# Criss-cross attention on eight cores: preparation of the value weights moved off GpSimd, four attention units turned on TensorE, and the scores of unit 25 moved behind the mixes of unit 23

### What is the reference?

```python
def _L0_conv_ref(x, wq, bq, wk, bk, wv, bv, gamma):   # x: (8, 512, 96, 96) f32
    q = jnp.einsum('bchw,oc->bohw', x, wq) + bq[None, :, None, None]   # 64 channels
    k = jnp.einsum('bchw,oc->bohw', x, wk) + bk[None, :, None, None]   # 64 channels
    v = jnp.einsum('bchw,oc->bohw', x, wv) + bv[None, :, None, None]   # 512 channels
    att_h = jax.nn.softmax(jnp.einsum('bchw,bcgw->bwhg', q, k), axis=-1)
    out_h = jnp.einsum('bcgw,bwhg->bchw', v, att_h)
    att_w = jax.nn.softmax(jnp.einsum('bchw,bchg->bhwg', q, k), axis=-1)
    out_w = jnp.einsum('bchg,bhwg->bchw', v, att_w)
    return gamma[0] * (out_h + out_w) + x
```

### Which lines change?

Five things change. (1) The loads of the value weights, which stood between the turned lines of loop step 20, stand two by two in steps 21 and 22. (2) ScalarE now scales and rounds a chunk in one instruction, VectorE makes the low half in one instruction from the raw chunk, and GpSimd has no part in it. (3) Units 22 to 25 are turned by four TensorE transposes into the unit's own score bank, and VectorE copies the bank out in one instruction; the identity for it is made by GpSimd. (4) The scores of unit 25 go from the head of step 23 to behind the mixes of unit 23, and VectorE's and ScalarE's parts of unit 25 go behind them: on VectorE the order at the end of the columns is now chunk 2 of the weights, the maximum of unit 25, chunk 3 of the weights, two `add_row`, `divide(25)`, two `add_row`, `turn(25)`; on ScalarE it is `exps(25)` with the staging of row unit 26 inside it, then the high half of chunk 3. (5) The staging of the first row unit is divided in its q and its k part, and both come earlier.

```diff
@@ -43,6 +43,7 @@
     SLOTS = 6
     TAIL = 4
     TERMS = 3
+    ON_PE = range(W // 4 - 2, W // 4 + 2)
     assert H == W and 2 * CQK == P and C % P == 0 and W % LINES == 0 and UP <= 512 and LINES == KT == 4
     x_blocks = x_grp.rearrange("(k p) g w j -> p k (g w j)", p=P)
@@ -63,18 +64,19 @@
         with ExitStack() as columns_only:
             wqk_hi = sb("wqk_hi", [P, KT, P], F32R, columns_only)
-            wqk_lo = sb("wqk_lo", [P, KT, P], F32R, columns_only)
             x_hi = sb("x_hi", [P, KT, UP], F32R, columns_only)
             x_lo = sb("x_lo", [P, KT, UP], F32R, columns_only)
             arrivals = sb("arrivals", [P, KT * C], F32, columns_only)
             probs_turned_odd = sb("probs_turned_odd", [L, LINES, L], F32, columns_only)
             x_turned_more = sb("x_turned_more", [L, TURNED - KEPT, C], F32, columns_only)
+            wqk_lo = sb("wqk_lo", [P, KT, P], F32R, columns_only)
         wv_hi = sb("wv_hi", [P, KT, C], F32R)
         wv_lo = sb("wv_lo", [P, KT, C], F32R)
         y_hi = sb("y_hi", [P, KT, UP], F32R)
         y_lo = sb("y_lo", [P, KT, UP], F32R)
-        sb("beyond_columns", [P, KT * C + UP + 2 * C - 2 * KT * UP])
+        beyond_columns = sb("beyond_columns", [P, KT * C + UP + 2 * C - 2 * KT * UP])
+        ident = beyond_columns[0:L, 0:L]
         wv_raw = arrivals[:, :].rearrange("p (k c) -> p k c", k=KT)
@@ -181,6 +183,7 @@
         pad_zeroed = sem("pad_zeroed")
         max_done, inv_done, probs_done, turn_done = (
             sem("max_done"), sem("inv_done"), sem("probs_done"), sem("turn_done"))
+        ident_ones, ident_made, turned_in_bank = sem("ident_ones"), sem("ident_made"), sem("turned_in_bank")
         column_staged, out_done = sem("column_staged"), sem("out_done")
         odd_y_out, y_out = sem("odd_y_out"), sem("y_out")
@@ -192,7 +195,7 @@
             return y_out, W // 2 + line - W + 1
-        wv_scaled, wv_lo_done = sem("wv_scaled"), sem("wv_lo_done")
+        wv_lo_done = sem("wv_lo_done")
         x_lo_done, y_lo_done = sem("x_lo_done"), sem("y_lo_done")
         def x_split(t, k):
@@ -278,8 +281,8 @@
                         load_x(t + AHEAD, j)
                     elif COLS - 2 <= t + AHEAD - 1 < COLS:
                         load_x(t + AHEAD - 1, j)
-                    if t == COLS - 4:
-                        load_wv(j)
+                    if COLS - 3 <= t < COLS - 1 and j >= LINES // 2:
+                        load_wv((t - (COLS - 3)) * 2 + j - LINES // 2)
             for line in range(COLS * LINES + TURNED, (COLS + 2) * LINES):
                 load_turned(line)
             for g in range(ROWS):
@@ -328,7 +331,7 @@
                 if u == 0:
                     pe.wait_ge(pad_zeroed, 1)
                 if unit_before(u) is not None:
-                    pe.wait_ge(probs_done, unit_before(u) + 1)
+                    pe.wait_ge(turn_done if unit_before(u) in ON_PE else probs_done, unit_before(u) + 1)
                 if u < COLS:
                     pe.wait_ge(column_staged, u + 1)
                 else:
@@ -338,6 +341,15 @@
                     q_over_k = qk[:, (u * LINES + j) * L:(u * LINES + j + 1) * L] if u < COLS else qk_line[:, line]
                     mm = pe.matmul(scores_of[u][:, j, :], q_over_k, k_line[:, line], start=True, stop=True)
                 mm.then_inc(scores_done, 1)
+
+            def turn(u):
+
+                if u == ON_PE[0]:
+                    pe.wait_ge(ident_made, 1)
+                pe.wait_ge(probs_done, u + 1)
+                for j in range(LINES):
+                    mm = pe.transpose(scores_of[u][:, j, :], probs[:, j, :], ident)
+                mm.then_inc(turned_in_bank, 1)
             def mix(u, j):
                 line = u * LINES + j
@@ -394,16 +406,21 @@
             mix(1, 2)
             mix(1, 3)
             for t in range(2, COLS):
-                scores(t + 2)
+                if t < COLS - 1:
+                    scores(t + 2)
                 if t + 3 < COLS:
                     for k in range(KT):
                         project_hi(t + 3, k)
                     for k in range(KT):
                         project_lo(t + 3, k)
+                if t + 1 in ON_PE:
+                    turn(t + 1)
                 for j in range(LINES):
                     mix(t, j)
+            scores(COLS + 1)
             for j in range(LINES):
                 mix(COLS, j)
+            turn(COLS + 1)
             for g in range(ROWS - 1):
                 u = COLS + g + 1
                 for k in range(KT):
@@ -446,16 +463,22 @@
             def split_wv(k):
-                act.wait_ge(wv_scaled, k + 1)
+                act.wait_ge(wv_in[k], 16)
                 act.wait_ge(proj_done, COLS * KT)
-                act.copy(wv_hi[:, k, :], wv_raw[:, k, :]).then_inc(wv_hi_done, 1)
-
-            def stage_row(g):
-
-                act.wait_ge(scores_done, COLS + g)
+                act.activation(wv_hi[:, k, :], wv_raw[:, k, :], ACT.Copy, scale=gamma_col).then_inc(wv_hi_done, 1)
+
+            def stage_q(g):
+
                 if g == 0:
                     act.wait_ge(*x_split(COLS - 1, KT - 1))
+                    act.wait_ge(qk_out, COLS)
+                else:
+                    act.wait_ge(scores_done, COLS + g)
                 act.copy(qk_line[:, :].rearrange("p (j w) -> p j w", w=W), by_rows(qk[:, :], g))
+
+            def stage_k(g):
+
+                act.wait_ge(scores_done, COLS + g)
                 act.copy(k_line[0:CQK, :].rearrange("p (j w) -> p j w", w=W), by_rows(qk[CQK:P, :], g))\
                    .then_inc(row_staged, 1)
@@ -466,8 +489,9 @@
                     e = act.activation(scores_of[u][:, j, :], scores_of[u][:, j, :], ACT.Exp, bias=neg_max[:, j:j + 1],
                                        accum_out=row_sum[:, j:j + 1])
                 e.then_inc(exp_done, 1)
-                if COLS - 1 <= u < UNITS - 1:
-                    stage_row(u + 1 - COLS)
+                if COLS <= u < UNITS - 1:
+                    stage_q(u + 1 - COLS)
+                    stage_k(u + 1 - COLS)
             def split_y(g, k):
@@ -501,19 +525,28 @@
                     exps(t + 2)
                 else:
                     take_column(t * LINES - 1)
-                    exps(t + 2)
+                    if t == COLS - 3:
+                        stage_k(0)
+                    if t < COLS - 1:
+                        exps(t + 2)
                     if t + 3 < COLS:
                         take_qk(t + 3)
+                    if t == COLS - 4:
+                        stage_q(0)
                     if t + 4 < COLS:
                         split_x(t + 4, 0)
                     take_column(t * LINES + 1)
                     for k in range(1, KT):
                         if t + 4 < COLS:
                             split_x(t + 4, k)
-                if t >= COLS - 3:
-                    split_wv(t - (COLS - 3))
+                if t == COLS - 2:
+                    split_wv(0)
+                    split_wv(1)
+                if t == COLS - 1:
+                    split_wv(2)
             take_column(W - 1)
-            split_wv(KT - 1)
+            exps(COLS + 1)
+            split_wv(3)
             act.wait_ge(wv_lo_done, KT)
             for k in range(KT):
@@ -562,6 +595,10 @@
                 if unit_before(u) is not None:
                     dve.wait_ge(mix_done, (unit_before(u) + 1) * LINES)
+                if u in ON_PE:
+                    dve.wait_ge(turned_in_bank, u - ON_PE[0] + 1)
+                    dve.tensor_copy(turned_of[u][:, :, :], scores_of[u]).then_inc(turn_done, 1)
+                    return
                 dve.wait_ge(probs_done, u + 1)
                 for a in range(0, L, BLOCK):
                     for b in range(0, L, BLOCK):
@@ -575,6 +612,15 @@
                     dve.wait_ge(*x_split(EARLY, KT - 1))
                 dve.tensor_copy(y_column(line), y_by_group(line)).then_inc(y_out, 1)
+
+            def split_wv(k):
+
+                dve.wait_ge(wv_hi_done, k + 1)
+                if k == KT - 1:
+                    dve.wait_ge(wv_lo_done, 1)
+                dve.scalar_tensor_tensor(out=wv_lo[:, k, :], in0=wv_raw[:, k, :], scalar=gamma_col,
+                                         in1=wv_hi[:, k, :].bitcast(F32), op0=ALU.mult, op1=ALU.subtract)\
+                   .then_inc(wv_lo_done, 1)
             def add_row(line):
@@ -615,7 +661,8 @@
             for t in range(COLS):
                 if t >= 2:
                     take_column(t * LINES - 2)
-                    row_max(t + 2)
+                    if t < COLS - 1:
+                        row_max(t + 2)
                 turn(t + 1)
                 if t == 0:
                     take_column(0)
@@ -623,13 +670,24 @@
                     row_max(t + 2)
                 if t < 2:
                     stage_column(t + 3)
+                if t == COLS - 1:
+                    split_wv(0)
                 take_column(t * LINES if t >= 1 else 2)
```

(30 more changed lines are left out.)

### What does the profiler show before the change?

The page is one execution under the profiler, slowest core; times in us unless marked ns, Lnnn a source line. Parts: engine busy times, 40 slices in busy tenths (PEclk is TensorE's granted clock), DMA queues, the critical chain, the costliest instruction groups (busy, mean ns, idle before and its releaser), DMA issues.

```text
span 476.6 us, 12648 instructions; the slowest of 8 cores (464.8 to 476.6 us)
## 1 busy us (share of the span) xinstructions
PE 450.3 (94%) x4896; PEld 424.1 (89%) x4896; DVE 360.5 (76%) x851; ACT 235.2 (49%) x701; POOL 195.3 (41%) x197
## 2 busy tenths in 40 slices
PE   4797999999999887899999999999999999999997
PEld 3676988899898676799999999999999999999996
DVE  3657988899899868577777777777777777777742
ACT  3645777677776664244444444444444444444210
POOL 0633666666666255323333333333333333333330
PEclk9858999999999979999999999999999999999999
DMA  7984899999999663556666666666666666666645
GB/s 175 270 211 131 208 252 254 255 258 262 260 230 254 177 162 95 168 166 197 197 197 197 199 198 199 200 199 200 199 199 199 200 199 200 200 199 200 199 133 198
DMA packets 62683, 96.51 MB, mean 202 GB/s; under 512 B 6304, under 2 KB 43680, under 8 KB 62624
## 3 DMA queue, kind: packets, MB, share of 16 engines
q1 hardware_dynamic: 62624, 95.71, 72.5%
HBM read 76.81 MB, written 18.87 MB: 201 GB/s over the span
## 4 chain that ended last, share of the span: by engine, by line
PE 76%; DMA 13%; DVE 2%; issue 2%; ACT 2%; SPq 2%; POOL 2%; POOLq 0%; DVEq 0%; ACTq 0%
PE v_ps L368 40%; PE y_ps L351 18%; DMA x_turned<-x_pix 6%; PE score_bank L339 5%; PE v_ps L351 4%; DMA x_turned_more<-x_pix 3%; DMA y<-x_grp 3%; PE v_ps L311 2%; PE y_ps L311 2%; PE v_ps L339 2%; DMA small<-gamma 1%; PE y_ps L317 1%; PE v_ps L317 1%; DVE probs_turned_even L568 1%; SPq L230 1%
## 5 line engine op out<-in xcount | busy, mean ns | idle before, releaser
L662 POOL TENSOR_TENSOR y_lo<-y,y_hi 128x384 fp32r<-128x384 f32 x96 | 96.8, 1010 | 187.4 <-ACT y_hi L479 185.4
L368 PE MATMUL v_ps<-y_hi,wv_hi 128*128 128x384 f32 x384 | 131.4, 342 | 4.3 <-DVE y L593 2.3
L368 PE MATMUL v_ps<-y_lo,wv_hi 128*128 128x384 f32 x384 | 129.2, 336 | 0.4 <-POOL y_lo L662 0.4
L368 PE MATMUL v_ps<-y_hi,wv_lo 128*128 128x384 f32 x384 | 128.9, 336 | 0.0
L568 DVE STREAM_TRANSPOSE probs_turned_even<-probs 32x128 f32<-32x128 f32 x324 | 97.5, 301 | 6.4
L479 ACT CAST y_hi<-y 128x384 fp32r<-128x384 f32 x96 | 49.0, 514 | 103.1 <-PE v_ps L368 85.6
L351 PE MATMUL y_ps<-probs_turned_even,x_turned 96*64 96x96 f32 x1792 | 83.0, 250 | 1.2 <-DVE probs_turned_even L568 0.8
L586 DVE TENSOR_TENSOR y<-y_ps,y 128x384 f32<-128x384 f32 x96 | 76.5, 870 | 8.1 <-PE y_ps L351 8.0
L351 PEld LDWEIGHTS y_ps<-probs_turned_even,x_turned 96*64 96x64 f32 x1792 | 76.4, 139 | 6.0 <-issue 3.0
L466 ACT ACTIVATE score_bank<-score_bank,small 96x96 f32<-96x96 f32 x144 | 43.2, 300 | 75.3 <-DVE small L549 75.2
L368 PEld LDWEIGHTS v_ps<-y_hi,wv_hi 128*128 128x128 f32 x384 | 72.2, 188 | 7.6 <-DVE y L593 2.6
(11 more groups left out here) (64 smaller groups left out, 576.8 us busy)
## 6 DMA issues: line engine op xcount, KB each, us to landing
x_turned<-x_pix SPq DMA_DIRECT2D x160, 192.0 KB, 5.0
y<-x_grp SPq DMA_DIRECT2D x24, 768.0 KB, 5.6
out<-y SPq DMA_DIRECT2D x46, 384.0 KB, 2.6
arrivals<-x_cols SPq DMA_DIRECT2D x47, 192.0 KB, 6.6
x_turned_more<-x_pix SPq DMA_DIRECT2D x32, 192.0 KB, 6.4
qk<-x_cols SPq DMA_DIRECT2D x28, 192.0 KB, 6.8
y<-x_cols SPq DMA_DIRECT2D x12, 192.0 KB, 7.3
qk_line<-x_cols SPq DMA_DIRECT2D x9, 192.0 KB, 7.0
```

Source lines behind the costliest of these rows:

```text
L368: mm = pe.matmul(v_ps[m][:, 0:UP], w[:, k, m * P:(m + 1) * P], ys[:, k, :], start=(k == 0 and n == 0), stop=(k == KT - 1 and n == TERMS - 1))
L662: pool.tensor_tensor(y_lo[:, k, :], y[:, k, group(g)], y_hi[:, k, :].bitcast(F32), ALU.subtract)\
```

### How long did it take before?

| | before |
|---|---|
| time, median of 3 runs | 477.36 us (477.08 to 478.08) |
| the profiled execution | 478.44 us, span of its slowest core (core 0) 476.6 us |
| spans of the eight cores | 464.8 to 476.6 us |
| mean granted TensorE clock by core | 0.971 (core 0) to 0.996 |
| busy in core 0's span: TensorE, VectorE, ScalarE, GpSimd | 94%, 76%, 49%, 41% |
| first value product on core 0 starts | 184.44 us |

### What happened to the run time?

The kernel now needs 0.81% more time.

The changed kernel takes 482.55 us (median of 7 runs, 480.4 to 484.31), the kernel before 478.08 us in the same comparison: a ratio of 1.0081 of the mean times, 95% interval 1.0045 to 1.0116. It is 0.8% slower, a small difference but clear of the noise. In some executions the cores of one die run at a lower clock: ratios and mean spans in this document leave those out, medians do not. The page of its profiled execution, core 0, answers to the page before: the span, and busy time by engine.

A forecast was written before the change was run, and what follows sets the result against it. TensorE bounds the row groups, unchanged; scores end 1.3 us earlier, the chain behind them takes 9.6 us against 9.1, chunk 2 may add 1, so the first value product starts 0.2 us later: 477.6 us, range 474.6 to 480.2.

The forecast's parts named there:

- The start of the chain: Ahead of the first value product: scores of unit 25 end near 174 us, about 1.3 us earlier than 175.3.
- 4 us less of waits for turned lines: TensorE before the scores of unit 25: paced weight loads save about 4 us of waiting for turned lines.
- The turns: TensorE before the scores of unit 25: up to three turns, each about four score products long, 0.85 us.
- The chain behind the scores: Scores of unit 25 to first value product: serial maximum, exponentials, staging, chunk 3, additions, division, y; 9.6 us against 9.1.
- the wait for chunk 2: VectorE ahead of the maximum of unit 25: waiting for weight chunk 2 may add 1 us.
- The clock: Stretch before the first value product: maybe low again behind some 6 us TensorE idle, roughly offset by the lighter stretch before.

The follow-up runs named there:

- the second trace of the old order: Kernel before with only the buffers in their new places and the two waits their overlaps need: 477.98 us, ratio 0.9985 to the kernel before.

### Why was the prediction wrong?

The prediction was 477.6 us, no real change; measured was 482.55 us, outside the range of 474.6 to 480.2. Below, the "stage" is the stretch from the end of the last column projection to the first value product, in the mean of the eight cores of one profiled execution.

**The main cause.** The change puts the scores of unit 25 behind the mixes of unit 23, and VectorE's low half of weight chunk 3 ahead of the four additions of unit 24. The stage grew by it from 26.0 to 28.1 us, 1.1 us ahead of the end of those scores and 1.1 us behind it. Ahead of it TensorE has the mixes of unit 23 more to do, 2.9 us. Behind it the low half waits for ScalarE, which first does the exponentials of unit 25 and the staging of the next row unit. So the additions, whose data were ready, stood behind an engine that was idle for 3.8 us on core 0, and TensorE waited 3.6 us in the mean for the first of them before it could mix the last line of unit 24. With nothing but VectorE's low halves of chunks 2 and 3 put behind the maximum and the additions, the stage was 25.7 us, the wait for the addition was gone, and the time 480.55 us. With the scores of unit 25 put back ahead of the mixes of unit 23 instead, the stage was 25.1 us and the time 481.42 us. Either way of loosening the series takes back the stage's whole loss. The medians of the slowest core fell by only 2.0 and 1.1 us, which their noise would cover, but the mean of the eight spans fell by 2.5 and 3.1 us, as the stage did by 2.5 and 3.0.

**The start of the chain: wrong, and this step failed.** The prediction let the scores of unit 25 end about 1.3 us earlier. Counted from the last column projection they ended 1.1 us later (17.9 against 16.9 us in the mean). Its sum was 4 us less of waits for turned lines against up to three turns at 0.85 us each, which already makes 1.45 us. So the mixes of unit 23, which it names as standing ahead of the scores now, went into the sum at nothing; they cost 2.9 us of TensorE at full clock, as the kernel without them ahead of the scores shows (12.12 us busy on one core instead of 15.06). That term alone turns 1.3 us earlier into 1.6 us later. With it stood three turns, 1.0 us together; against it stood 1.6 us less idle time of TensorE (3.4 to 1.9 us in the mean) and, by difference an estimate of about 1.2 us, a higher granted clock (0.95 instead of 0.88). So this step missed by 2.4 us, more than the whole 1.9 us by which the first value product came later than forecast (2.1 us instead of 0.2).

The second term that was off is the waits. The 4 us were core 0's own sum in the trace of before (0.55, 1.35, 0.81 and 1.38 us). In the mean of the eight cores these waits were 2.5 us before and 2.1 us after, so 0.4 us went, not 4. They moved from units 21 and 22 to units 23 and 24. The kernel asks for a turned line only when the mixes of an earlier line have freed its slot: on core 0 a line was issued at 168.66 us, right behind the mixes that freed the slot, took 5.97 us, and TensorE waited the last 2.14 us of it. That the waits moved there because TensorE passed the units in between faster fits this, but was not tested by itself. With the four weight loads together again the waits were 2.1 us as well, the stage 29.9 us and the time 484.42 us, so the pacing itself was no loss, only a far smaller gain than counted on.

**The turns: overpriced.** Each was put at 0.85 us, the time of four score products. The chain shows 0.33 us for the four transposes, and VectorE's copy takes 0.54 us. Turning on TensorE was not what made the kernel slower: with the turns on VectorE again and the rest as changed, the stage was 29.1 us and the time 483.01 us. The Trainium skill, "TensorE: Matmul & The Clock Gate", Part 4 on the transpose of TensorE, says that its output goes to PSUM and that a VectorE copy has to follow; the trace agrees, and that copy is what the scores of unit 25 waited 0.7 us for when they stood early.

**The chain behind the scores: right, and the cost seen.** The prediction added up 9.6 us (its terms make 9.5) from the scores of unit 25 to the first value product, and up to 1 us more for the wait for chunk 2, against 9.1 us before. The changed kernel took 9.5 us on core 0 (179.05 to 188.58), 9.5 to 11.0 us over the cores, 10.2 us in the mean, and 9.5 us on every core when the loads stood early enough for chunk 2. What it did not ask is whether the additions had to be in that chain; moving two calls of VectorE made it 6.7 us. The wait of TensorE for the PSUM bank of unit 24's last line was not foreseen, but it lies beside the chain: the additions would have been as late without it.

**The clock: half right.** The prediction expected a lower clock behind the idle time and a lighter stretch before it, and let the two offset each other. Up to the end of the scores the granted clock rose from 0.88 to 0.95 in the mean, and from there to the first value product it fell from 0.95 to 0.73, so that the stage as a whole went from 0.900 to 0.869. In the 10 us behind the first value product it was 0.74 instead of 0.85, but the row groups to the end took only 0.2 us longer. On core 0 the mixes of unit 23 behind the 2.14 us wait ran at the lower of the two rates, 2.83 us for 32 products instead of 1.49; in the kernel before, the mixes of unit 22 had done so, 2.83 us too, behind a wait of 1.38 us.

**What stays open.** The mean of the eight spans rose by 3.3 to 3.9 us, and the stage accounts for 2.1 us of it by the profiled execution of before, 2.7 us by the second trace of the old order; the row groups add 0.2 us. The rest, from 0.4 to 1.6 us, is not located. In the profiled executions the last projection ends 0.7 us later, where the order of the work is nearly the same, but two executions of the old order differ there by 2 us. The new places of the buffers are not the reason (0.9985, 0.9957 to 1.0014, with them alone). With the low halves moved back the mean span was still 1.4 us above the kernel before (about 1.2 us to either side), and with the scores moved back 0.8 us, which is within the noise. The move of the weights' preparation off GpSimd and the earlier staging were never run by themselves, so their own part is not known.

### What carries over to other kernels?

When a step is moved behind other work, write that work into the sum with its price: here the mixes of unit 23 were named and counted at nothing, and cost 2.9 us. Where an engine takes its work in a fixed order, ask of every wait in that order what ready work stands behind it; here two low halves of weights behind the ready work instead of ahead of it made the stretch 6.7 us instead of 10.2. Take a wait that is to be saved from all cores, not from the slowest, and ask where it goes when the work gets faster: lines that are requested as slots come free can come late somewhere else. A step moved nearer to the point that consumes it turns its whole latency into the path, so add up that latency before moving it.

### What did the runs show of the hardware?

Four TensorE transposes of 96x96 f32 took 0.33 us where four score products with a 128-row contraction, eight instructions, took 0.85 us, and with the copy out of PSUM (0.54 us) the turn of a unit took less than a third of the 2.81 us of nine block transposes on VectorE. On core 0 of the changed kernel the products right behind a wait of 2.14 us on TensorE ran at the lower clock, 2.83 us for 32 of them instead of 1.49. That is no rule: with the turns on VectorE, the 32 products right behind a wait of 2.18 us on core 1 took 1.54 us, at full clock.
